# One transformer kernel: linear attention from one batch a step to two on 64x64 tiles, and first attention by heads

## The chip, the cores and the metric

The kernel runs on one core of a Trainium2 chip. The metric is the device time of one execution in microseconds (us). A core has five engines with programs of their own: TensorE (PE, matrix products), VectorE (DVE), ScalarE (ACT), GpSimd (POOL) and SyncE (SP, which here issues DMA transfers). They meet only at semaphores. SBUF has 128 partitions (rows); PSUM, where PE writes, has eight banks of 512 float32 per partition.

## What is computed

Six layers, with a residual and a norm around each, over 4 batches of 256 tokens of width 256: softmax attention with a memory term, a top-k layer, a mixture of experts, linear attention by the gated delta rule with its own gated feed-forward part, causal attention on a latent, a second mixture of experts. The change touches the first and the fourth. Cut to these:

```python
def _L0_attn_ref(x, Wq, Wk, Wv, memory, memory_norm, memory_weight):   # 32 query heads of 8 (4 groups x 8 heads)
    ...
    scores = jnp.einsum('bsqhd,bthd->bqhst', qh, kh) * scale
    probs = jax.nn.softmax(scores, axis=-1)
    a_dot = jnp.einsum('bqhst,bthd->bsqhd', probs, vh)
    ...
def _L1_attn_ref(x, ...):
    H, DK, DV = (32, 48, 96)
    def step(S, inp):                      # gated delta rule, token by token
        qt, kt, vt, gt, bt = inp
        S = S * jnp.exp(gt)[..., None, None]
        mem = jnp.einsum('bhk,bhkv->bhv', kt, S)
        delta = (vt - mem) * bt[..., None]
        S = S + jnp.einsum('bhk,bhv->bhkv', kt, delta)
        o = jnp.einsum('bhk,bhkv->bhv', qt * scale, S)
        return (S, o)
    ...
    h = rmsnorm(x, rms1_w)
    q = short_conv(h @ Wq, conv_q_w)       # likewise k and v; four taps, then silu; q and k normed
    g = -jnp.exp(A_log) * jax.nn.softplus(h @ Wa + dt_bias)
    beta = jax.nn.sigmoid(h @ Wb)
    o = gated_delta_rule(q, k, v, g, beta)
    o = rmsnorm(o, gnorm_w) * jax.nn.silu((h @ Wg).reshape(b, t, H, DV))
    h2 = x + o.reshape(b, t, VD) @ Wo
    ff = rmsnorm(h2, rms2_w)
    return h2 + jax.nn.silu(ff @ W1) * (ff @ W3) @ W2
```

## The kernel before

**Linear attention.** The delta rule is done by chunks. Within a chunk the tokens' corrections solve a unit-triangular system, and its inverse is built by doubling: 32x32 diagonal blocks by four levels (2, 4, 8, 16), then 64, then 128. A step takes one batch, four heads and two chunks of 128 tokens. A hardware loop over 8 head groups and 4 batches makes 32 steps, and two more drain the pipeline: a step's front (projections, convolution, gates, decay matrices, key products) is done for step i, its back (inversion, deltas, state, inner products) for step i-1, and the output projection for step i-2. PE does the pieces of all three in an order written out by hand in `gdn_pe`'s `step`: a half-level `level_y(n)`, something of the front, `level_z(n)`, and so on. After every half-level PE's result goes through VectorE (a mask or an addition, and L1599's 32x32 transposes) before the next can start. `y2`, `z2`, `w2`, `y3`, `z3` then join blocks of 32 to 64 and 128. The names in `L[...]` are semaphores; `ready(name)` waits for one. ACT evicts PSUM (L1349, L1350 the projections with the first tap, L1393 the transposed keys, L1440 the deltas), and applies Silu and Exp, whose tables it loads in between (L1323, L1370). VectorE does the other taps (L1579) and the state's products (L1678 onwards). POOL does masks, norm weights (L1492) and the inversion's first factors (L1518). SP streams each head group's weights ahead. Ahead of the loop POOL clears the buffers that hold padded heads or triangles (L1463).

PE works in tiles of its 128x128 array: a matmul on 32 rows and 32 columns uses one of 16 sub-arrays, and those on other rows and columns may run beside it. The 32x32 levels go over four such tiles, `q`, in turn:

```python
for u in range(U):
    for q in range(4):
        r = slice(BLK * q, BLK * q + BLK)
        ins = pe.matmul(bank[0][r, u * 16:(u + 1) * 16]..., Am[r, u, BLK * q:BLK * q + BLK], ...
```

**First attention.** A unit is one head and one group of 32 columns of a chunk; there are 128. A round issues for three units the scores (L290), whose row maxima VectorE takes (L475), for three units of six rounds ago the transposed scores (L328), whose exponent ACT takes (L406), and the values (L340) of three units before that. Three banks hold scores and three transposed scores.

**Around them** the gated feed-forward part of the linear layer goes over its 704 hidden columns in chunks of 88 (L1310 up, L1316 down).

Of the kernel before, what the change touches and what calls it, by code (L numbers as in the profile page):

```python
# [16 lines left out]
P = 128  # L17

B, S, D = 4, 256, 256
N = B * S  # L20
# [7 lines left out]
class Steps:  # L28
# [9 lines left out]
    def wait(self, alone=False):  # L38
        self.eng.wait_ge(self.sem, self.base + self.k)
        if alone:  # L40
            self.eng.sem_inc(self.passed, 1)
# [10 lines left out]
def build(nc, A, out, stages=6, start=0):  # L52
    ctx = ExitStack()
    with ctx:
# [6 lines left out]
        ARENA = 26 * 1024  # L61
# [15 lines left out]
        bank = [ctx.enter_context(nc.psum_tensor(f"bank{i}", [P, 512], F32)) for i in range(8)]  # L77
# [63 lines left out]
        def store_xT_act(act, layer):  # L141
            n = 0
            for half in range(2):
                for c in range(DC):
                    n += 1
                    act.wait_ge(xT_blocks, 4 * layer + n)
                    act.activation(x_T[:, c, half * 512:(half + 1) * 512], bank[4 + 2 * c + half][:, :],
                                   ACT.Copy).then_inc(xT_ready, 1)
# [10 lines left out]
        a0_wq = wk("a0_wq", [P, DC, QW])  # L159
        a0_wk = wk("a0_wk", [P, DC, QW])  # L160
# [11 lines left out]
        a0_neg = wk("a0_neg", [P, QC, N])  # L172
        neg_end, arena_at[0] = arena_at[0], neg_at
        PB = 6
# [5 lines left out]
        a0_ri = wk("a0_ri", [P, ST * NQ, HC])  # L180
# [15 lines left out]
        a0_qm_blocks = sem("a0_qm_blocks")  # L196
        a0_qm_ready = sem("a0_qm_ready")
# [4 lines left out]
        a0_o_blocks = sem("a0_o_blocks")  # L202
        a0_o_read = sem("a0_o_read")
# [7 lines left out]
        RU, LAG = 3, 6  # L211
        ROUNDS0 = -(-NU // RU) + LAG + 2

        def round_units(r):
            return [u for u in range(RU * r, RU * r + RU) if 0 <= u < NU]

        def chunks_ending(r):
            return [x for x in range(len(CHUNKS)) if end_of[x] - 1 in round_units(r)]

        def mem_tiles(r):  # L220
            return [t for t in (2 * r - 2, 2 * r - 1) if 0 <= t < NT]
# [15 lines left out]
        def attn0_pe(pe):  # L237
# [45 lines left out]
            def scores(u):  # L283
# [3 lines left out]
                if u >= RU:  # L287
                    pe.wait_ge(a0_max, u - RU + 1)
                for st in range(ST):
                    ins = pe.matmul(bank[u % RU][:, st * S:(st + 1) * S],  # L290
# [4 lines left out]
            def memory_dots(t):  # L295
                if t == 0:
                    pe.wait_ge(a0_elu_ready, 1)
                if t >= 3:
                    pe.wait_ge(a0_mem_read, t - 2)
                for c in range(QC):  # L300
                    ins = pe.matmul(bank[3 + t % 3][:, 0:NQ * MW], a0_elu[:, c, t * P:(t + 1) * P], a0_mem[:, c, :],
# [2163 lines left out]
```

## Time and profile before

| what | value |
|---|---|
| median of 3 runs | 2347.36 us (2345.61 to 2353.78) |
| profiled execution, its own time | 2346.24 us |
| span of its trace | 2344.5 us |
| mean granted clock of TensorE (1.00 is the full level) | 0.912 |
| first attention, from the start to | 234.6 us |
| linear attention before its loop | 458.2 to 496.9 us |
| its loop and the two drain steps | 496.9 to 1958.1 us |
| its feed-forward part | 1958.1 to 2056 us |

In the rows, a line number with an L is one of the kernel, the tile names come from the program (`arena` is a large shared SBUF buffer, `bank` PSUM), and a group of like instructions that follow each other is one row of a timeline, with its count.

### The profile page before, as it was taken

The numbers are of one execution on the slowest core, as the hardware profiler recorded it, in microseconds if no ns is written. First come the engines' busy times: TensorE is split into PE (matmuls) and PEld (weight loads), VectorE is DVE, ScalarE is ACT, GpSimd is POOL, SyncE is SP. The second block draws the span as 40 slices with busy tenths as digits, with TensorE's granted clock in tenths as the row PEclk, the third lists the DMA queues.
The fourth block names the chain that finished last, engine by engine and source line by source line (L and its number), as shares of the span: only waits on it lengthen the run. The fifth ranks groups of instructions, "written<-read, shape, count | busy, mean of one in ns | idle before, by whom it ended". The sixth has DMA issues, their size and how long they took to land.

```text
span 2344.5 us, 72614 instructions
## 1 busy us (share of the span) xinstructions
PE 1937.1 (83%) x29760; PEld 1445.6 (62%) x29760; DVE 1326.3 (57%) x3271; ACT 1026.6 (44%) x2064; POOL 551.4 (24%) x776
## 2 busy tenths in 40 slices
PE   6998219769889989889889889899898887988874
PEld 4665115457777777777677677677677763555532
DVE  2654674445765666666756756756656632144368
ACT  3345102344554554554554554544545523133345
POOL 3100100023323333333333233233233220010023
PEclk9999558969999999999999999999999977999798
DMA  3000201100000000000000000000000001000000
GB/s 71 1 2 16 59 0 34 47 2 0 0 20 7 0 20 7 4 17 7 11 10 7 20 0 7 20 0 7 20 0 7 0 2 37 0 1 1 1 0 18
DMA packets 50311, 28.22 MB, mean 12 GB/s; under 512 B 27166, under 2 KB 49486, under 8 KB 50254
## 3 DMA queue, kind: packets, MB, share of 16 engines
q1 hardware_dynamic: 50254, 27.43, 4.4%
q8 instruction: 40, 0.66, 0.1%
q14 instruction: 17, 0.14, 0.0%
HBM read 26.37 MB, written 1.05 MB: 12 GB/s over the span
## 4 chain that ended last, share of the span: by engine, by line
PE 54%; DVE 23%; issue 12%; ACT 10%; POOL 1%; DMA 0%; DVEq 0%; ACTq 0%; POOLq 0%; SPq 0%
DVE arena L1579 8%; PE bank L1141 4%; PE bank L1120 3%; PE bank L1061 3%; PE bank L1293 3%; PE bank L290 2%; PE bank L743 2%; PE bank L1078 2%; PE bank L1310 2%; PE bank L340 2%; ACT L1323 2%; PE bank L1259 2%; PE bank L1270 2%; PE bank L1109 2%; PE bank L1286 2%
## 5 line engine op out<-in xcount | busy, mean ns | idle before, releaser
L1579 DVE SCALAR_TENSOR_TENSOR arena<-arena 128x256 f32<-128x256 f32 x672 | 329.9, 539 | 5.7
L1498 POOL TENSOR_TENSOR arena<-arena,quadrant 128x1024 f32<-128x1024 f32 x33 | 66.1, 2004 | 592.8 <-DVE arena L1599 592.8
L1120 PE MATMUL bank<-arena 128*128 128x128 f32 x1024 | 149.0, 290 | 18.3 <-ACT arena L1393 18.3
L1091 PEld LDWEIGHTS bank<-arena 32*32 32x32 f32 x8448 | 85.9, 106 | 125.3 <-issue 125.2
L1091 PE MATMUL bank<-arena 32*32 32x16 f32 x8448 | 97.0, 181 | 65.1 <-DVE arena L1599 62.5
L1349 ACT ACTIVATE arena<-bank 128x256 f32<-128x256 f32 x224 | 88.6, 395 | 136.5 <-PE bank L1070 69.3
L1120 PEld LDWEIGHTS bank<-arena 128*128 128x128 f32 x1024 | 126.9, 195 | 24.5 <-ACT arena L1393 21.4
L1440 ACT ACTIVATE arena<-bank 128x384 f32<-128x384 f32 x99 | 48.7, 492 | 197.8 <-PE bank L1286 115.7
L1657 DVE TENSOR_TENSOR res<-res,bank 128x512 f32 (+1 forms) x34 | 23.4, 688 | 178.1 <-PE bank L1141 178.1
L475 DVE TENSOR_REDUCE arena<-bank 128x2 f32<-128x512 f32 x128 | 80.8, 686 | 68.1 <-PE bank L290 68.0
L1078 PE MATMUL bank<-g_wg,arena 128*128 128x384 f32 x256 | 117.7, 591 | 0.0
L1678 DVE TENSOR_TENSOR arena<-bank,arena 128x384 f32<-128x384 f32 x33 | 18.4, 558 | 164.7 <-PE bank L1279 164.7
L1141 PE MATMUL bank<-g_wo,arena 128*128 128x256 f32 x408 | 110.0, 408 | 1.1 <-ACT arena L1402 1.1
L1518 POOL TENSOR_TENSOR arena<-arena,minus_pairs 32x256 f32<-32x256 f32 x128 | 81.6, 638 | 121.5 <-DVE arena L1672 115.9
L1350 ACT ACTIVATE arena<-bank,arena 128x256 f32<-128x256 f32 x224 | 110.1, 492 | 0.0
L1103 PEld LDWEIGHTS bank<-arena 32*32 32x32 f32 x8448 | 87.7, 109 | 33.0 <-issue 29.4
L1103 PE MATMUL bank<-arena 32*32 32x16 f32 x8448 | 99.8, 183 | 3.9 <-DVE arena L1588 2.3
L1070 PE MATMUL bank<-x_T,g_wv 128*128 x384 | 100.0, 396 | 0.0
L406 ACT ACTIVATE arena<-bank 128x512 f32<-128x512 f32 x128 | 67.6, 598 | 58.7 <-PE bank L328 58.7
L2300 POOL TENSOR_TENSOR res<-res,arena 128x512 f32<-128x512 f32 x32 | 37.4, 1168 | 228.0 <-DVE arena L2288 228.0
L328 PE MATMUL bank<-arena 32*128 32x256 f32 x512 | 87.9, 410 | 0.0
L1323 ACT ACT_TABLE_LOAD x66 | 84.7, 1283 | 2.0
(362 smaller groups left out, 4620.4 us busy)
## 6 DMA issues: line engine op xcount, KB each, us to landing
g_wv<-in_g_wv SPq DMA_DIRECT2D x8, 384.0 KB, 3.5
g_wg<-in_g_wg SPq DMA_DIRECT2D x8, 384.0 KB, 4.0
g_wo<-in_g_wo SPq DMA_DIRECT2D x8, 384.0 KB, 3.2
arena<-in_f_w SPq DMA_DIRECT2D x3, 704.0 KB
m_wi<-in_m_wi SPq DMA_DIRECT2D x16, 128.0 KB, 2.2
g_wk<-in_g_wk SPq DMA_DIRECT2D x16, 96.0 KB, 2.4
g_wq<-in_g_wq SPq DMA_DIRECT2D x16, 96.0 KB, 2.5
m_stage<-in_m_wgT SPq DMA_DIRECT2D x8, 176.0 KB
```

The source lines that it names most:

```text
L328: ins = pe.matmul(bank[3 + u % RU][:, tc * S:(tc + 1) * S], a0_km[r, HC * c + hl, b * S + tc * P:b * S + (tc + 1) * P], a0_qm[r, x % 2, :] ...
L1070: ins = pe.matmul(bank[6 + m // 2][:, (m % 2) * S:(m % 2 + 1) * S], g3_wv[:, c, m * P:(m + 1) * P], h_T[:, c, bass.ds(b * S, S)], start=(c ...
L1078: ins = pe.matmul(bank[4 + st][:, 0:GV], hb[:, c, st * P:(st + 1) * P], g3_wg[:, c, :], start=(c == 0), stop=(c == DC - 1))
L1091: ins = pe.matmul(bank[0][r, u * 16:(u + 1) * 16].rearrange("p (b s) -> p b s", s=s), Am[r, u, BLK * q:BLK * q + BLK], TT_c[r, u, :].rearr ...
L1103: ins = pe.matmul(bank[1][r, u * 16:(u + 1) * 16], T_c[r, u, :], Yc[r, u, :], start=True, stop=True)
L1120: ins = pe.matmul(bank[dst + st][:, h * P:(h + 1) * P], src[:, h // 2, st * P:(st + 1) * P], kM[:, h, st * P:(st + 1) * P], start=True, st ...
L1141: ins = pe.matmul(bank[3][:, st * D:(st + 1) * D], oT[:, st, m, :], g3_wo[:, m, :], start=(m == 0), stop=(m == VC - 1))
L1323: act.add_instruction(mybir.InstLoadActFuncSet(name=nc.get_next_instruction_name(), engine=mybir.EngineType.Activation, act_func_set_id=6, ...
L1349: act.activation(x[:, m, PAD:], p, ACT.Copy)
L1350: ins = act.activation(y[:, m, :], p, ACT.Copy, scale=cwb[:, m0 + m, CS - 1:CS])
L1518: ins = pool.tensor_tensor(T_c[r, :, :], Am[r, :, BLK * q:BLK * q + BLK], minus_pairs[r, :].unsqueeze(1).to_broadcast([BLK, U, BLK]), ALU. ...
L1579: ins = dve.scalar_tensor_tensor(y[:, m, :], x[:, m, tap:tap + S], cwb[:, m0 + m, tap:tap + 1], y[:, m, :], ALU.mult, ALU.add)
```

## The change

Linear attention now takes two batches, four heads and four chunks of 64 tokens in a step; batch b stands on partitions 64b to 64b+63, and so the matmuls of deltas, states and inner products are on 64 rows (or 48) by 64 columns, one tile for each batch and half. The 64 to 128 join is gone; the recurrence over chunks has four terms instead of two. There are 16 steps and two drains, all written out: no hardware loop. Banks 0 to 3 belong to levels, deltas, states and inner products; banks 4 to 7 are a ring handed out in the order of `SLOTS`, where a piece waits for the piece of four places before to be read (`take`; the third word of an entry names the event that frees it). `after(engine, name, step)` waits for the event `name` of a step. A head group's weights come in three transfers instead of six. The residual is put into the new token order by eight DMAs, the layer's input is no longer transposed before its norm, and POOL clears less. The feed-forward part has chunks of 128 instead of 88, its first two weights are loaded early. First attention goes by heads: the four groups of a head together, with four score banks and three of transposed scores; the values of a head go four groups together. The last mixture's weights are staged in the arena, and the output goes in four transfers.

The diff, cut to what decides the order on the engines:

```diff
-RU, LAG = 3, 6
-ROUNDS0 = -(-NU // RU) + LAG + 2
...
-    for r in range(ROUNDS0):
-        for t in mem_tiles(r):
             memory_dots(t)
-        for i in range(RU):
-            for u in round_units(r)[i:i + 1]:
-                scores(u)
-            for u in round_units(r - LAG)[i:i + 1]:
                 scores_T(u)
-        for x in chunks_ending(r - LAG - 2):
-            outputs(x, r)
-        for u in round_units(r - LAG - 1):
             values(u)
...
+SB, TB, TLAG = 4, 3, 4
+HEADS0 = B * NH
+STEPS0 = HEADS0 + TLAG + 4
...
+    for h in range(STEPS0):
+        for u in units_of(h):
+            scores(u)
...
+            max_rows(x)
+        groups = groups_T(h)
+        for group in groups[:1]:
+            for u in group:
                 scores_T(u)
+        for u in units_of(h - TLAG - 1):
             values(u)
+        for group in groups[1:]:
+            for u in group:
+                scores_T(u)
...
-HG = 4
-    with pe.Fori(0, NG) as hg, pe.Fori(0, B) as b:
-        step(hg * B + b, hg, b, True, True, True)
-    step(NG * B, None, None, False, True, True)
...
+HG, CK, NC, NB = 4, 64, 4, 2
 NG = H // HG
+NI = NG * NB
...
+SLOTS = ("L0 0 D0, L1 0 D1, tv0 1 R0, tv1 1 R1, pk0 0 xk0, tv2 1 R2, tv3 1 R3, pk1 0 xk1, pq0 0 xq0, pq1 0 xq1, "
+         "pv0 0 xv0, pv1 0 xv1, pv2 0 xv2, tkk0 0 kd0, tkk1 0 kd1, oT0 2 oe0, oT1 2 oe1, oT2 2 oe2, oT3 2 oe3, "
+         "g0 1 gs0, g1 1 gs1, kk0 0 PT0, kk0 0 PT0, g2 1 gs2, tkq0 0 sqq0, g3 1 gs3, tkq1 0 sqq1, "
+         "kk1 0 PT1, kk1 0 PT1, ou0 2 res0, ou1 2 res1")
...
+def take(pe, name, i, k=0):
+    n = slot[name, i] + k
+    if n >= 4:
+        after(pe, *held[n - 4])
+    return bank_of(name, i, k)
...
+    for s in range(NI + 2):
+        i, j, k = s, s - 1, s - 2
+        front, back, outp = i < NI, 0 <= j < NI, 0 <= k < NI
...
+        def last_z():
+            after(pe, "Y2", j)
+            for u in range(U):
+                for b in range(NB):
+                    e, o = slice(CK * b, CK * b + BLK), slice(CK * b + BLK, CK * b + CK)
+                    ins = pe.matmul(bank[1][e, u * BLK:(u + 1) * BLK], Y2[o, u, :], W_c[o, u, :],
+                                    start=True, stop=True)
+            ins.then_inc(G["Z"], 1)
...
+                for b in range(NB):
+                    r = slice(CK * b, CK * b + CK)
+                    ins = pe.matmul(bank[2][r, h * DV:(h + 1) * DV], TTf[r, c * HG + h, :], R[r, c * HG + h, :],
+                                    start=True, stop=True)
+            ins.then_inc(G[f"d{c}"], 1)
...
+        if back:
+            level_y(3)
+        if front:
+            project("pv0", 4)
+        if back:
+            level_z(3)
+        if front:
+            project("pv1", 5)
+        if back:
+            last_y()
+        if front:
+            project("pv2", 6)
+        if back:
+            last_z()
+        if front:
+            tok_kq("tkk0", 0, 0)
+        if back:
+            deltas(0)
+        if front:
+            tok_kq("tkk1", 1, 0)
         if outp:
+            outputs_T(0)
+        if back:
+            outer(0)
         if outp:
+            outputs_T(1)
...
+        if front:
+            tok_kq("tkq0", 0, 1)
+        if back:
+            from_state(3)
+            gates(3)
+        if front:
+            tok_kq("tkq1", 1, 1)
+        if back:
+            deltas(3)
+        if front:
+            products(1)
+        if outp:
...
+            for m in range(VC):
+                spread(f"xv{m}", xv, yv, m, 4)
+            after(act, "yk1", i)
+            after(act, "e3", i - 2)
+            silu("siluk", lambda m: kq[i % 2][:, m, :, 0, :, :], yk, 2)
+        if back:
+            after(act, "Y", j)
+            for b in range(NB):
+                o = slice(CK * b + BLK, CK * b + CK)
+                ins = act.activation(Y2[o, :, :].rearrange("p u n -> p (u n)"), bank[0][o, :], ACT.Copy)
+            ins.then_inc(G["Y2"], 1)
+            after(act, "Z", j)
+            after(act, "TTd", j)
+            for b in range(NB):
+                e = slice(CK * b, CK * b + BLK)
+                ins = act.activation(TTf[e, :, BLK:CK], bank[1][e, :].rearrange("p (u n) -> p u n", u=U), ACT.Copy,
+                                     scale=-1.0)
+            ins.then_inc(G["TTf"], 1)
+            after(act, "o3", j - 1)
+            evict("d0", "dl0", dl[:, 0, :, :])
+            after(act, "s0", j)
+            act.activation(St[:, :, :, :].rearrange("p b m v -> p b (m v)"), ps[:, 0:2, 0:2 * DV], ACT.Copy)\
+                .then_inc(G["S0"], 1)
...
+            after(pool, "gs3", j)
+            pool.tensor_tensor(gt[:, :, :], gt[:, :, :], g3_gn[:, :].unsqueeze(1).to_broadcast([P, U, DV]),
+                               ALU.mult).then_inc(G["gtw"], 1)
+        if front:
+            after(pool, "A1", i)
+            after(pool, "kdc", i)
+            after(pool, "gtw", j)
+            after(pool, "Z", i - 1)
+            after(pool, "TTd", i - 1)
             for q in range(4):
                 r = slice(BLK * q, BLK * q + BLK)
+                st_.done(pool.tensor_tensor(W_c[r, :, :], Am[r, :, q % 2 * BLK:(q % 2 + 1) * BLK],
+                                            minus_pairs[r, :].unsqueeze(1).to_broadcast([BLK, U, BLK]), ALU.mult))
+            st_.wait()
+            pool.tensor_tensor(W_c[:, :, :], W_c[:, :, :], ident_blk[:, :].unsqueeze(1).to_broadcast([P, U, BLK]),
+                               ALU.add).then_inc(G["T1"], 1)
 def gdn_dve(dve):
...
+        if front:
+            conv_v((2,))
+        if back:
+            from_state(3)
+        if front:
+            for x in range(2):
+                matrices(x)
+                triangles(x)
```

**Place A, linear attention, the last exchange of 32 blocks (`last_y`, `last_z`).** PE before, first; then PE after, from the last `level_z` (L1131) over the last projections (L1099), `last_y` (L1147) and `last_z` (L1156) to the key transposes (L1218) and the first deltas (L1171):

```order
-L1209 MATMUL bank<-arena 32x32 x16
-L1141 MATMUL bank<-g_wo,arena 128x256 x3
-L1054 ISA
-L1221 MATMUL bank<-arena 32x32 x16
-L1228 MATMUL bank<-arena 32x32 x8
-L1141 MATMUL bank<-g_wo,arena 128x256 x3
```

```order
+L1131 MATMUL ps<-arena 32x16 x64
+L1099 MATMUL ps<-x_T,g_kqv 128x512 x2
+L1147 MATMUL ps<-arena 32x32 x32
+L1099 MATMUL ps<-x_T,g_kqv 128x512 x2
+L1156 MATMUL ps<-arena 32x32 x32
+L1218 MATMUL ps<-ident,arena 128x128 x4
+L1171 MATMUL ps<-arena 64x96 x8
```

Before, half an output projection (L1141) stood between the two halves of the exchange; now it is a value projection, and twice the tiles. On ACT, after: the copies of the value blocks (L1404, L1405), the table load and Silu of the keys (L1409), then the evictions Y2 (L1492), TTf (L1498) and of the first deltas (L1504):

```order
+L1404 ACTIVATE arena<-ps 128x2x256
+L1405 ACTIVATE arena<-ps,g_cw 128x512
+L1409 ACT_TABLE_LOAD
+L1409 ACTIVATE arena<-arena 128x2x4x64 x2
+L1492 ACTIVATE arena<-ps 32x512 x2
+L1498 ACTIVATE arena<-ps 32x16x32 x2
```

Y2's eviction moved behind the copies of the last value block and the keys' Silu; before, two evictions of outputs stood ahead of it.

**Place B, the end of a step.** PE after: `from_state(3)` (L1209), gate 3 (L1240), query transposes (L1218), the last deltas (L1171), key products (L1230), outputs (L1259), inner products (L1198):

```order
+L1209 MATMUL ps<-arena 64x96 x16
+L1240 MATMUL ps<-g_wg,x_T 128x384 x2
+L1218 MATMUL ps<-ident,arena 128x128 x4
+L1171 MATMUL ps<-arena 64x96 x8
+L1230 MATMUL ps<-arena 64x128 x16
```

VectorE after, in the same place: a term of the state (L1740), the third convolution's last block (L1672), `from_state(3)` (L1729 to L1733), and the eight products of keys (L1755), A0, PT0, A1, PT1 by pairs; PT0 frees the bank that gate 3 takes:

```order
+L1740 TENSOR_TENSOR arena<-arena,ps 128x384
+L1672 SCALAR_TENSOR_TENSOR arena<-arena,g_cw 128x512 x3
+L1729 TENSOR_TENSOR arena<-ps,arena 128x2x2x96
+L1732 TENSOR_TENSOR arena<-arena 128x384
+L1733 TENSOR_TENSOR arena<-ps,arena 128x2x2x96
+L1755 TENSOR_TENSOR arena<-ps,arena 128x4x64 x8
```

The gates moved from the levels to the end of the step, and each now takes a ring bank.

**Place C, first attention on PE.** Before, a round: scores (L290) and transposed scores (L328) in turn, then values (L340). After, a step of one head: scores (L314), transposes of maxima and outputs (L335, L368), transposed scores of the first three groups (L347), the values of a head (L359):

```order
-L290 MATMUL bank<-arena 128x256 x2
-L328 MATMUL bank<-arena 128x256 x2
-L290 MATMUL bank<-arena 128x256 x2
-L328 MATMUL bank<-arena 128x256 x2
-L340 MATMUL bank<-arena 32x256 x6
```

```order
+L314 MATMUL ps<-arena 128x256 x8
+L368 MATMUL ps<-ident,arena 128x128 x2
+L335 MATMUL ps<-ident,arena 128x128 x2
+L347 MATMUL ps<-arena 128x256 x6
+L359 MATMUL ps<-arena 32x256 x8
```

The four groups' scores now follow each other, and so do the values.

## Rows read from the trace of the kernel before

**Rows 1.** Windows of linear attention: before its loop, loop, feed-forward part.

```profile
core 0: us, PE busy (x) PEld busy (x) DVE busy (x) ACT busy (x) POOL busy (x), PEclk, DMA share, GB/s
458.15:496.88 38.73, 16.90 (x68) 14.44 (x69) 9.88 (x27) 16.58 (x34) 8.92 (x20) 0.50 0.00 0
496.88:1958.08 1461.20, 1294.47 (x25804) 1043.50 (x25805) 901.75 (x2176) 742.67 (x1545) 453.78 (x580) 0.95 0.03 9
1958.08:2056.00 97.92, 90.34 (x279) 49.23 (x280) 23.77 (x54) 15.27 (x24) 0.00 (x0) 0.94 0.03 6
```

**Rows 2.** PE's timeline of a steady step: start, duration, instruction [idle ahead].

```profile
1035.30 0.72 PE L1091 MATMUL bank<-arena 32*32 32x16 f32 x64 [1.86 <-DVE arena L1599]
1035.95 1.56 PE L1078 MATMUL bank<-g_wg,arena 128*128 128x384 f32 x4
1037.34 1.04 PE L1109 MATMUL bank<-ident,arena 128*128 128x128 f32 x8
...
1038.98 1.98 PE L1128 MATMUL bank<-arena,upto 128*128 128x512 f32 x4
1040.89 0.73 PE L1091 MATMUL bank<-arena 32*32 32x16 f32 x64
...
1049.36 0.69 PE L1209 MATMUL bank<-arena 32*32 32x32 f32 x32 [0.80 <-DVE arena L1599]
1049.99 1.56 PE L1141 MATMUL bank<-g_wo,arena 128*128 128x256 f32 x6
...
1054.00 1.14 PE L1237 MATMUL bank<-arena 64*64 64x64 f32 x16
...
1057.98 1.13 PE L1259 MATMUL bank<-arena 128*128 128x96 f32 x8 [0.20 <-ACT arena L1435]
...
1077.57 0.72 PE L1091 MATMUL bank<-arena 32*32 32x16 f32 x64 [1.93 <-DVE arena L1599]
1078.21 2.49 PE L1078 MATMUL bank<-g_wg,arena 128*128 128x384 f32 x4
```

**Rows 3.** Windows around a step's idle stretch, and in the first drain step.

```profile
1075.30:1078.70 3.40, 1.47 (x68) 1.01 (x67) 3.29 (x10) 3.37 (x7) 0.00 (x0) 1.00 0.00 0
1078.70:1082.10 3.40, 3.40 (x12) 2.29 (x10) 2.67 (x8) 1.67 (x4) 0.00 (x0) 0.50 0.00 0
...
1897.90:1918.30 20.40, 15.18 (x564) 13.06 (x554) 6.87 (x16) 3.69 (x9) 4.58 (x3) 0.50 0.02 4
```

**Rows 4.** ACT's groups by line and shape: busy us, mean ns.

```profile
L1370 ACT ACT_TABLE_LOAD x32 | 41.1, 1283 | 0.6
...
L1393 ACT ACTIVATE arena<-bank 128x512 f32<-128x512 f32 x64 | 34.7, 595 | 0.4
```

**Rows 5.** Groups of VectorE and POOL by line and shape.

```profile
L1579 DVE SCALAR_TENSOR_TENSOR arena<-arena 128x256 f32<-128x256 f32 x672 | 329.9, 539 | 5.7
...
L1678 DVE TENSOR_TENSOR arena<-bank,arena 128x384 f32<-128x384 f32 x33 | 18.4, 558 | 164.7 <-PE bank L1279 164.7
...
L1518 POOL TENSOR_TENSOR arena<-arena,minus_pairs 32x256 f32<-32x256 f32 x128 | 81.6, 638 | 121.5 <-DVE arena L1672 115.9
...
L1492 POOL TENSOR_TENSOR arena<-arena,g_gn 128x768 f32<-128x768 f32 x34 | 55.6, 1634 | 78.6 <-DVE arena L1610 78.6
```

**Rows 6.** VectorE's timeline in first attention, two rounds' row maxima.

```profile
203.60 1.89 DVE L475 TENSOR_REDUCE arena<-bank 128x2 f32<-128x512 f32 x3 [1.04 <-PE bank L290]
207.02 1.89 DVE L475 TENSOR_REDUCE arena<-bank 128x2 f32<-128x512 f32 x3 [1.53 <-PE bank L290]
```

**Rows 7.** PE's timeline in the latent attention: scores on four row tiles in turn.

```profile
2093.08 0.63 PE L1903 MATMUL bank<-arena 32*128 32x256 f32 x8
```

**Rows 8.** POOL's timeline ahead of the loop.

```profile
489.56 6.99 POOL L1463 MEMSET arena<- 128x1024 f32 x14
```

**Rows 9.** PE's groups of the feed-forward part.

```profile
L1310 PE MATMUL bank<-x_T,arena 128*88 128x512 f32 x128 | 56.9, 607 | 0.8 <-ACT x_T L952 0.8
...
L1316 PE MATMUL bank<-arena 88*128 88x256 f32 x128 | 27.9, 380 | 1.5 <-DVE arena L1741 1.5
```

**Rows 10.** The page's instruction queue: packets, MB, share of 16 engines.

```profile
q8 instruction: 40, 0.66, 0.1%
```

**Rows 11.** PE's timeline in the loop's first pass.

```profile
522.65 0.31 PE L1103 MATMUL bank<-arena 32*32 32x16 f32 x8 [0.65 <-issue]
```

More of the change, by code:

```diff
@@ L1139, in outputs @@
[L1139 to L1150 removed]
+                    ins.then_inc(G[f"z{n}"], 1)
@@ new lines, in inner @@
+                def inner(c):
+                    after(pe, f"dl{c}", j)
+                    if c:
+                        after(pe, f"X{c - 1}", j)
+                    else:
+                        after(pe, "X3", j - 1)
+                    for h in range(HG):
+                        for b in range(NB):
+                            r = slice(CK * b, CK * b + CK)
+                            ins = pe.matmul(bank[3][r, h * DV:(h + 1) * DV], PT[j % 2][r, c * HG + h, :],
+                                            dl[r, c % 2, h, :], start=True, stop=True)
+                    ins.then_inc(G[f"o{c}"], 1)
@@ new lines, in from_state @@
+                def from_state(c):
+                    after(pe, f"Sa{c - 1}" if c > 1 else "S0", j)
+                    for i_ in range(2):
+                        for m in range(2):
+                            for b in range(NB):
+                                for hh in range(2):
+                                    r = slice(KP * hh, KP * hh + KP)
+                                    ins = pe.matmul(bank[hh][CK * b:CK * b + CK, (2 * i_ + m) * DV:(2 * i_ + m + 1) * DV],
+                                                    kq[j % 2][r, m, c, i_, b, :], St[r, b, m, :], start=True, stop=True)
+                    ins.then_inc(G[f"e{c}"], 1)
@@ L1151, in outputs_T, with outputs @@
+                def outputs(x):
+                    pe.wait_ge(g3_wout, 16 * (k // 2 + 1))
+                    after(pe, "oe3", k)
+                    p = take(pe, f"ou{x}", k)
+                    for a in range(2):
                         for m in range(VC):
-                            ins = pe.transpose(bank[2 + st][:, m * P:(m + 1) * P], og[:, st, m * P:(m + 1) * P],
-                                               ident[:, :])
-                    ins.then_inc(L["oTb"], 1)
+                            ins = pe.matmul(p[:, a * D:(a + 1) * D], oT[:, 2 * x + a, m, :], g3_wo[:, m, :],
+                                            start=(m == 0), stop=(m == VC - 1))
+                    ins.then_inc(G[f"ou{x}"], 1)
@@ L1231, in step @@
                 if outp:
                     outputs(1)
-                if back:
-                    ready("z2s")
-                    pe.sem_inc(pe_passed, 1)
-                    for u in range(U):
-                        ins = pe.matmul(bank[0][0:64, u * 64:(u + 1) * 64], Am[64:P, u, 0:64], TTf[64:P, u, 64:P],
-                                        start=True, stop=True)
-                    ins.then_inc(L["y3"], 1)
-                if front:
-                    ready("kd")
-                    ready("sq")
-                    products("QK", 4, qS, 0)
@@ L1399, in step @@
[L1399 to L1410 removed]
+                    after(act, "eq", i - 1)
```

1499 lines of the change are left out of this document (756 added, 743 removed), and 13 rows, old and new, of tables (EVENTS, LOOP_SEMS).

## The prediction

> **What bounds the kernel now.** I read the windows of the linear-attention layer first [rows 1]: the columns to compare are TensorE's (PE) with the other engines'. In the loop, 1461.2 us of the span, PE is busy for 1294.5 (89%), VectorE (DVE) for 901.8, ACT for 742.7, POOL for 453.8. So PE sets the pace, with the places at which it waits. From one second level to the next it is 42.3 us here (1077.57 - 1035.30 [rows 2]); over the whole loop, less some 65 us for the two drain steps, 1461.2 us are 43.6 us for each of 32 steps, so two batches cost 87.1 us, 77 of them busy. PE's timeline over one step [rows 2] gives the price of each kind of matmul; a float32 matmul stands there as two records, a transpose as one. The one long wait of the step is in front of the second level: 1.86 us, for VectorE's 32x32 transposes. Third, the windows around that wait [rows 3]: in the stretch behind it the granted clock is 0.50, the lower level (1.2 GHz), for 3.4 us, and the gates and transposes issued there take longer: the gate 2.49 us where the step before has 1.56 [rows 2], with the transposes 1.7 us lost. In the first drain step, where PE has gaps, the clock is 0.50 for 20 us.
>
> **A new step: PE's work.** One new step does two batches. Records at the full-clock prices of rows 2, start to start:
> - Eight half-levels (four y, four z), of 128 records 32x16 each where a step had 64; by the row at 1035.30, 0.65 us for 64, so 1.30 each: 10.4 us.
> - 28 projection and 4 exponent records of 512 columns; the exponents row has 4 in 1.91 us, 0.478 each: 15.3.
> - 16 gate records of 384 columns at 1.45/4: 5.8. 24 output records of 256 columns at 1.50/6: 6.0.
> - 40 transposes 128x128 (values 12, keys and queries 16, outputs 12) at 1.04/8 and a start for each group: 5.4.
> - The last exchange within a block of 64, 128 records 32x32 at 0.63/32: 2.5.
> - The 64-row tiles, which the trace doesn't show in this form: deltas and inner products 128 records of 96 columns, state updates and reads 144 of 96, key products 64 of 128. One 96-column record alone I estimate at 0.10 us (a lone 64-column tile goes at 1.07/16 = 0.067, one of 96 columns on all rows at 0.13), 128 columns at 0.135. Without any overlap that is 35.8 us; with two tiles sharing fully in the deltas and inner products and four in the rest, 12.2. The nearest rows are the levels, four tiles at 0.010 a record, and the old exchange, two tiles at 0.020, both well below what a lone tile could do. So I stay near the low end: 0.060 for the pairs, 0.033 and 0.045 for the fours, and 0.1 for each of 16 changes of shape: 17.0.
>
> Together 62.4 us.
>
> **A new step: waits.** The order excerpts show the two main ones.
> - Last exchange (place A). Its second half needs Y2, evicted by ACT. Ahead of that on ACT stand the copies of the third value block (1.1 us, 128x512 at 0.595 [rows 4]), a table load of 1.28 [rows 4], the Silu of the keys (1.15) and the eviction (1.1); with hand-overs 4.8 us. PE has only the last projection to issue before, and that is what the copies wait for.
> - Gate 3 (place B) needs a ring bank; the next that comes free is PT0's. On VectorE that stands behind the rest of the third convolution (0.6), the three operations of from_state(3) (3 x 0.558 [rows 5]) and two products (0.7 each): 3.9 us after e3, and nothing is issued between.
> - The next step's first level needs V, behind POOL: the norm's weights (3.27, two of 1.634), four passes of 1.2 over twice the columns of a 0.638 one [rows 5], 1.08 for the identity, then 0.85 on VectorE. PE has 11.4 us of work there; 1.0 is left.
> - TTf's eviction 0.85, two ring slots of the transposed keys 1.6, the state copy before e3 0.95: 3.4.
>
> Sum 13.1 us. Three places leave PE idle long enough to look like the one of rows 3, and each costs some 2 us of half clock: 6. A step is 62.4 + 13.1 + 6 = 81.5; I use **81 us**. VectorE has 46 to 51 us of work in it (21 convolution taps of 128x512 instead of twice 21 of 128x256 at 0.539 [rows 5] are the largest part), ACT 33, POOL 25: not the bound; a wait that I didn't see costs at most what its engine has queued, 2 to 5 us.
>
> **The loop.** First step 42 (front alone), second 75, 14 at 81, one without a front 59, the last 17: 15 x 81 + 112 = 1327 us against 1461.2 [rows 1], **-134**.
>
> **The rest.**
> - First attention (place C). A round of three units takes 207.02 - 203.60 = 3.42 us [rows 6], and 128 units are 43 rounds, 147 us. A new step has four units: 16 score records at 0.063 [rows 7] 1.0, 16 transposed ones at 0.08, as three banks don't let all four go together, 1.3, values 1.0 (estimate by the same row), transposes and waits 0.8: 4.1 us, 32 steps 131. VectorE's four maxima (1.89 x 4/3 = 2.5 [rows 6]) stay under it. With some 4 us at the end: -20. Bounds: -40 without the waits, -5 if the fourth unit of a head always waits for an exponent.
> - Ahead of the loop POOL's memsets (7 us of its 9 before the first step [rows 8]) go, and the transposes of the layer's input (about 4.6 us of PE); eight small matmuls and two exponentials come, about 2: -10. Bounds 0 and -14, as the copies to the other token order, by DMA, hide or don't.
> - Gated FFN: eight chunks of 88 rows become six, so a quarter of 56.9 and of 27.9 us of PE goes [rows 9]: -21.
> - Four output transfers instead of one: +1.
>
> Sum -134 - 20 - 10 - 21 + 1 = -184, from the profiled execution's 2346.2 us: 2162. The median of the runs shown lies 1 us above that execution, so nothing is added: **2160 us**.
>
> **Rivals.**
> *Full clock.* If PE's idle stretches turn out shorter than the old one, the 6 us go: P = 75, loop 1237, 2070 us. For it: an old step falls once only, and recovers. Against it: three waits of over 1.8 us.
> *Half clock through the tail.* From deltas to output products PE has gaps everywhere, as in the drain step, where 15.2 us of busy PE in 20.4 left the clock at 0.50 [rows 3]. The tail has some 24 us of work; at half clock, less the waits that this swallows and the 6 counted, 6 more: P = 87, loop 1417, 2250 us.
> *The 64-row tiles don't share the array*, the other side: 35.8 instead of 17.0 us, P = 100, loop 1612, 2447 us; with half of it, P = 90.5, 2300. The change loses from P = 93 on (15P + 112 = 1461 + 50). Against it: the levels' four row tiles write one bank, and 64 of their records take 0.65 us [rows 2].
> The Trainium skill, "TensorEngine Tiling (Array Packing)", section Restrictions and Gotchas, says that different row tiles cannot access the same PSUM bank simultaneously. Deltas and inner products send both batches' row tiles into one bank, so by it their 128 records would go singly, 5 us more by the estimate above (0.10 for 0.060), P = 86; the trace of before has the levels' row tiles in one bank at 10 ns a record, and doesn't agree.
> *Starved of instructions.* The code of 18 steps is read once, without a loop. A step has 1600 records on PE and as many weight loads; if each 256 of these 3200 stop it for 0.65 us, the one pause without a releaser in the old loop's first pass [rows 11], that is 8 us: P = 89, 2280 us. Against it: most of the kernel before is unrolled too, and its instruction queue took 0.1% of the DMA engines' time [rows 10].
> The Trainium skill, "Runtime: NRT & Kernel Launch", section Instruction fetch mechanics, gives blocks of 256 instructions and calls the cost of their edges mostly hidden; by it this rival is nothing. No run shows it at this rate.
>
> **Chances.** The forecast 45%, full clock 25, half clock in the tail 17, tiles apart 8, starved 5. Faster means by over 0.3%, which is about what a measurement of this kernel tells from no change. Slower by as much needs P above 93, so the tiles apart, or two rivals together: 0.11; within 0.3%: 0.03; faster: 0.86. The forecast's own range, with attention and the pre-loop at their bounds, is 2120 to 2210. The full range reaches from the full clock with first attention at its bound (2040) to tiles that share half (2300), with the starved program inside; what is left out is tiles that don't share at all, two rivals of one side together, and half of what first attention may give beside a full clock, under 2 in 10.
>
> **What would show it.** The distance of two first levels 78 to 84 us; PE waiting for Y2's eviction, gate 3's bank and V for about 5, 4 and 1 us; clock 0.50 behind them and 1.00 elsewhere; 60 ns a record in the deltas; first attention 20 us shorter, the FFN 21. It is wrong if deltas go at 100 ns, if PE waits with no releaser at even distances, if VectorE is busy over 80% of a step, or if the clock is 0.50 for more than 10 us of one.

## The result and the profile after

The changed kernel takes 2257.42 us (median of 4 runs, 2250.51 to 2265.45) against 2346.49 for the kernel before beside it: a ratio of 0.9616, interval 0.9577 to 0.9656. The profiled execution took 2255.34 us, its span is 2253.6 and its mean granted clock 0.840 (before 0.912). It is faster, and in the range, but by 89 us where 186 were forecast.

By stage, read from PE's timelines of both traces (a stage begins with PE's first transpose for it, the loop with its first matmul):

| stage | before | after | change | forecast |
|---|---|---|---|---|
| first attention | 235.0 | 232.9 | -2.1 | -20 |
| top-k layer, first mixture (to its last product group) | 213.8 | 207.6 | -6.2 | 0 |
| from there to the loop | 48.1 | 35.0 | -13.1 | -10 |
| loop and drains | 1461.2 | 1400.9 | -60.3 | -134 |
| gated feed-forward part | 96.2 | 79.6 | -16.6 | -21 |
| latent attention, second mixture, output | 290.2 | 297.6 | +7.4 | +1 |

The 6 us in layers that the change leaves alone, and most of the last 7, are stretches at the other clock level in the same work: the latent layer's first product group takes 14.02 us after and 7.13 before, the gate of the first mixture 4.14 and 6.97. First attention's 2 us lie ahead of its rounds, in projections that take 3.70 us after and 5.64 before. So the loop and first attention are what is to be explained: 74 and 18 us short of the forecast.

PE's timeline of a steady step after, the counterpart of [rows 2] (start, duration, instruction, idle ahead):

```profile
1023.61 1.26 PE L1120 MATMUL ps<-arena 32*32 32x16 f32 x128 [1.46 <-DVE arena L1870]
...
1025.60 1.35 PE L1131 MATMUL ps<-arena 32*32 32x16 f32 x82
1028.03 0.83 PE L1131 MATMUL ps<-arena 32*32 32x16 f32 x46 [1.08 <-issue]
1028.79 3.75 PE L1099 MATMUL ps<-x_T,g_kqv 128*128 128x512 f32 x4
...
1034.47 0.78 PE L1131 MATMUL ps<-arena 32*32 32x16 f32 x70
1036.37 0.67 PE L1131 MATMUL ps<-arena 32*32 32x16 f32 x58 [1.12 <-issue]
1036.96 1.98 PE L1099 MATMUL ps<-x_T,g_kqv 128*128 128x512 f32 x4
...
1061.81 1.92 PE L1156 MATMUL ps<-arena 32*32 32x32 f32 x64 [4.94 <-ACT arena L1492]
...
1073.39 0.88 PE L1171 MATMUL ps<-arena 64*64 64x96 f32 x16
1074.20 1.56 PE L1240 MATMUL ps<-g_wg,x_T 128*128 128x384 f32 x4
...
1091.81 2.90 PE L1240 MATMUL ps<-g_wg,x_T 128*128 128x384 f32 x4 [4.04 <-DVE arena L1755]
...
1107.76 1.26 PE L1120 MATMUL ps<-arena 32*32 32x16 f32 x128 [1.46 <-DVE arena L1870]
```

The three waits that the prediction walked to are there, at their places and nearly at their sizes: the last exchange behind Y2 4.94 us (4.8 said), gate 3 behind PT0 4.04 (3.9), the next first level 1.46 (1.0). New to me are the places in the middle of a half-level, at which PE stops "<-issue": no engine had anything to hand over. And behind the first stop the four projection records take 3.75 us, where 1.98 is the full clock's price and that of the four behind the second stop; gate 3 takes 2.90 where the gate ahead takes 1.56. The granted clock (the last column but two) is at its lower level in three stretches of this step: at the first levels, behind the wait for Y2, and behind gate 3's.

```profile
1025.60:1032.47 6.87, 5.79 (x133) 3.14 (x132) 1.92 (x4) 0.00 (x0) 0.67 (x1) 0.51 0.02 5
...
1059.80:1070.04 10.24, 7.99 (x114) 6.42 (x116) 0.66 (x1) 4.46 (x9) 0.32 (x1) 0.51 0.09 38
...
1090.30:1097.10 6.80, 5.29 (x34) 3.68 (x38) 1.36 (x5) 0.00 (x0) 0.00 (x0) 0.51 0.00 0
```

Together that is some 24 us, with PE (the second number) busy for 19 of them.

The first levels follow each other at 84.15 us here; from 685.70 to 1702.46 twelve steps take 1016.8 us, 84.7 each. PE's waits over the loop, after (us in total, times, longest):

```profile
PE ps L1156 <- ACT arena L1492: 75.5, 16, 4.9
PE ps L1240 <- DVE arena L1755: 60.5, 15, 4.0
PE ps L1131 <- issue: 40.6, 47, 2.1
PE ps L1120 <- DVE arena L1870: 33.1, 16, 7.3
PE ps L1171 <- DVE arena L1732: 25.8, 16, 1.7
PE ps L1248 <- ACT arena L1438: 16.6, 26, 0.7
PE ps L1209 <- DVE arena L1740: 15.2, 15, 1.0
PE ps L1120 <- issue: 8.8, 22, 0.8
...
PE ps L1099 <- issue: 7.1, 3, 2.8
```

With one of 0.6 the "issue" rows are 57.1 us, 3.6 a step. Where PE has nothing but levels to do, in the drain, these stops show a pace:

```profile
1793.02 0.30 PE L1131 MATMUL ps<-arena 32*32 32x16 f32 x7 [1.21 <-issue]
...
1796.76 0.30 PE L1120 MATMUL ps<-arena 32*32 32x16 f32 x7 [0.33 <-issue]
...
1800.70 0.40 PE L1131 MATMUL ps<-arena 32*32 32x16 f32 x14 [0.46 <-issue]
...
1804.72 0.40 PE L1120 MATMUL ps<-arena 32*32 32x16 f32 x14 [0.57 <-issue]
```

They stand 3.74 to 4.02 us apart, whatever the other waits in between, and 128 matmul records apart (14 + 114 in the later ones), so 256 instructions with their weight loads. The row of the page that answers to [rows 10], and that of the DMA queues from 1790 to 1814 us, say what these are:

```profile
q8 instruction: 229, 3.75, 0.7%
...
q8 instruction: 7, 0.11, 1.9%
```

229 packets of instructions instead of 40, and in the drain seven of them in 24 us. In the trace these start 3.6 to 4.1 us apart, and each of the six stops from 1793.02 to 1812.21 ends 1.3 to 1.5 us after a packet of its own is in. From 600 to 1700 us the kernel before brings no such packet, the changed one 164.

In first attention VectorE's maxima, the counterpart of [rows 6], are 14.41 us apart for three heads (163.88 to 178.29), 4.80 us a head; before, four units took 4/3 x 3.42 = 4.56:

```profile
163.88 2.48 DVE L500 TENSOR_REDUCE arena<-ps 128x2 f32<-128x512 f32 x4 [1.21 <-PE ps L314]
...
178.29 2.49 DVE L500 TENSOR_REDUCE arena<-ps 128x2 f32<-128x512 f32 x4 [1.21 <-PE ps L314]
```

PE in the same stretch: scores 16 records, then 12 transposed, then the values:

```profile
161.10 1.68 PE L359 MATMUL ps<-arena 128*32 128x256 f32 x16
162.72 1.17 PE L314 MATMUL ps<-arena 32*128 32x256 f32 x16
...
172.41 1.09 PE L359 MATMUL ps<-arena 128*32 128x256 f32 x16
173.43 1.17 PE L314 MATMUL ps<-arena 32*128 32x256 f32 x16
174.44 1.15 PE L347 MATMUL ps<-arena 32*128 32x256 f32 x12
175.51 1.68 PE L359 MATMUL ps<-arena 128*32 128x256 f32 x16
177.13 1.17 PE L314 MATMUL ps<-arena 32*128 32x256 f32 x16
```

Scores are 1.0 us as forecast, transposed ones 0.09 a record (1.44 for 16; 1.3 forecast), but the values 1.62 (1.0 forecast). Not in every head, though: in one of three the same 16 records, in the same order, take 1.02 (172.41 to 173.43). ScalarE's exponents (L427, three to a row, 0.6 each) tell the two apart:

```profile
161.09 1.57 ACT L427 ACTIVATE arena<-ps 128x512 f32<-128x512 f32 x3 [2.06 <-PE ps L347]
...
169.72 1.57 ACT L427 ACTIVATE arena<-ps 128x512 f32<-128x512 f32 x3 [1.71 <-PE ps L347]
```

For the values at 161.10 the last unit's exponent is the first of the row at 161.09. Taken one by one, the records of three groups start within 0.03 us there, those of the fourth 0.63 us behind. For the values at 172.41 the last exponent is in at 171.29, and all four groups start within 0.04 us. So the 0.6 us is a wait for the last unit's exponent; PE is busy with the other three groups meanwhile, and so it stands in no row as idle time.

### The profile page after: what moved, and what is told of

Its sections match the earlier page's. It is cut to its first block and busy times, and to the rows that moved or that the text cites. A ratio compares the mean times of both kernels' runs of the same rounds, so it can differ in the third digit from the quotient of the medians.

```text
span 2253.6 us, 65926 instructions
## 1 busy us (share of the span) xinstructions
PE 1696.2 (75%) x29484; PEld 1111.0 (49%) x29484; DVE 1155.6 (51%) x2245; ACT 751.2 (33%) x1397; POOL 493.9 (22%) x420
## 3 DMA queue, kind: packets, MB, share of 16 engines
q8 instruction: 229, 3.75, 0.7%
## 5 line engine op out<-in xcount | busy, mean ns | idle before, releaser
L1672 DVE SCALAR_TENSOR_TENSOR arena<-arena,g_cw 128x512 f32<-128x512 f32 x336 | 287.5, 910 | 12.9 <-ACT arena L1405 12.9
L1099 PE MATMUL ps<-x_T,g_kqv 128*128 128x512 f32 x448 | 264.4, 722 | 11.5 <-issue 7.1
L1404 ACT ACTIVATE arena<-ps 128x512 f32<-128x512 f32 x112 | 66.9, 598 | 411.6 <-PE ps L1099 411.6
L1240 PE MATMUL ps<-g_wg,x_T 128*128 128x384 f32 x256 | 119.8, 598 | 60.5 <-DVE arena L1755 60.5
L1120 PEld LDWEIGHTS ps<-arena 32*32 32x32 f32 x8192 | 85.4, 113 | 111.5 <-DVE arena L1870 46.4
L1131 PE MATMUL ps<-arena 32*32 32x16 f32 x8192 | 101.8, 188 | 41.7 <-issue 40.6
L1099 PEld LDWEIGHTS ps<-x_T,g_kqv 128*128 128x128 f32 x448 | 88.6, 218 | 85.6 <-issue 80.1
L1131 PEld LDWEIGHTS ps<-arena 32*32 32x32 f32 x8192 | 90.7, 117 | 79.1 <-issue 77.4
L1120 PE MATMUL ps<-arena 32*32 32x16 f32 x8192 | 93.9, 186 | 46.2 <-DVE arena L1870 33.1
L1729 DVE TENSOR_TENSOR arena<-ps,arena 128x384 f32<-128x384 f32 x48 | 26.6, 554 | 173.9 <-PE ps L1209 173.7
L500 DVE TENSOR_REDUCE arena<-ps 128x2 f32<-128x512 f32 x128 | 80.2, 686 | 57.7 <-PE ps L314 57.4
L1171 PE MATMUL ps<-arena 64*64 64x96 f32 x1024 | 71.9, 293 | 32.4 <-DVE arena L1732 27.5
L1240 PEld LDWEIGHTS ps<-g_wg,x_T 128*128 128x128 f32 x256 | 50.8, 220 | 90.8 <-issue 72.0
L1259 PE MATMUL ps<-g_wo,arena 128*128 128x256 f32 x384 | 92.5, 392 | 3.1 <-ACT arena L1420 2.2
L1755 DVE TENSOR_TENSOR arena<-ps,arena 128x256 f32<-128x256 f32 x128 | 45.2, 416 | 93.1 <-PE ps L1230 93.1
L2449 POOL TENSOR_TENSOR res<-res,arena 128x512 f32<-128x512 f32 x32 | 37.4, 1170 | 232.9 <-DVE arena L2437 232.9
L427 ACT ACTIVATE arena<-ps 128x512 f32<-128x512 f32 x128 | 67.4, 598 | 62.4 <-PE ps L347 62.4
```

The costliest lines, as they stand in the source:

```text
L427: act.activation(a0_pT[:, u % PB, :], bank[SB + t_slot[u] % TB][:, :], ACT.Exp).then_inc(a0_probs, 1)
L500: dve.tensor_reduce(a0_qtok[:, b * ST:(b + 1) * ST, c * P + g * GR + HC * DH + hl], bank[s_slot[u] % SB][:, :].rearrange("p (a n) -> p a n ...
L1099: ins = pe.matmul(p[:, :], g3_kqv[:, c, blk * P:(blk + 1) * P], h_T[:, c, i % 2 * 512:(i % 2 + 1) * 512] .rearrange("p (c b t) -> p b c t" ...
L1120: ins = pe.matmul(bank[0][r, u * 16:(u + 1) * 16].rearrange("p (b s) -> p b s", s=half), Am[r, u, q % 2 * BLK:(q % 2 + 1) * BLK], V_c[r, u ...
L1131: ins = pe.matmul(bank[1][r, u * 16:(u + 1) * 16], W_c[r, u, :], Yc[r, u, :], start=True, stop=True)
L1171: ins = pe.matmul(bank[2][r, h * DV:(h + 1) * DV], TTf[r, c * HG + h, :], R[r, c * HG + h, :], start=True, stop=True)
```

## The experiments

The theory after this reading: the step is what the prediction has, plus a feed of PE's instructions of 256 in about 3.8 us, which the levels outrun; and every wait, the feed's too, costs again through the clock behind it. Rivals: the waits don't add up, since another chain holds the step; unrolling costs at every block of instructions, not only where PE outruns it; the stops belong to the levels themselves.

**ScalarE's order.**

```diff
-for m in range(VC): spread(f"xv{m}", xv, yv, m, 4)
-silu("siluk", ...)
-Y2 evicted
+spread("xv0", ...); silu("siluk", ...); spread("xv1", ...)
+Y2 evicted
+spread("xv2", ...)
```

> ScalarE's order changed alone: the keys' Silu right after the first value block's copies, Y2's eviction ahead of the third block's copies. Theory (waits and what they do to the clock): the 4.94 us before the last exchange go, and with them the half-clock stretch behind it, about 2 us: 7 us a step, 15 steps, -104, about 2155 us. Rival 1 (the clock doesn't change): -74, about 2183 us. Rival 2 (another chain bounds the step, so the wait comes back before gate 3 or the next first level): less than 2 us a step, above 2230 us.

2145.18 us; ratio to the kernel before 0.9132 (0.9091 to 0.9172). Steps between 600 and 1700 us take 74.9 to 79.4, some 77.2 on average, 7.5 less than the changed kernel's. PE's timeline at the place:

```profile
1010.53 1.99 PE L1099 MATMUL ps<-x_T,g_kqv 128*128 128x512 f32 x4
1012.45 1.20 PE L1156 MATMUL ps<-arena 32*32 32x32 f32 x64
1013.58 0.66 PE L1218 MATMUL ps<-ident,arena 128*128 128x128 f32 x4
1014.94 0.89 PE L1171 MATMUL ps<-arena 64*64 64x96 f32 x16 [0.70 <-ACT arena L1501]
```

No wait stands ahead of the exchange, which takes 1.20 us instead of 1.92, the deltas 0.89 instead of 1.55. Of the 7.5 us 4.9 were the wait; the rest was clock (granted 0.91 from 800 to 1600 us, against 0.86). Both rivals fall for this wait.

**VectorE's order.** A0 and PT0 went ahead of `from_state(3)`, the third convolution's last part behind it.

```diff
-conv_v((2,)); from_state(3); A0, PT0, A1, PT1
+A0, PT0; from_state(3); conv_v((2,)); A1, PT1
-"... cc yv0 yv1 yv2 A0 PT0 A1 PT1 ..."
+"... cc yv0 yv1 A0 PT0 yv2 A1 PT1 ..."
```

> VectorE's order changed alone: A0 and PT0 ahead of from_state(3), the third convolution's last block behind it. Theory: gate 3's wait of 4.04 us falls to under 0.6, its half-clock stretch (about 1.8 us) goes with it: 5.4 us a step, -81, about 2176 us. Rival 1 (clock unchanged): -54, about 2203 us. Rival 2: the last deltas or the next first level wait instead: above 2235 us.

2251.56 us, 0.9557 (0.9519 to 0.9596): nothing gained that could be told from the changed kernel's 0.9616. The edit did not do what it was meant to do. The events of an engine are numbers in the order of that table, and `conv_v((2,))` issues all three of yv0, yv1 and yv2, so the number that gate 3 waited for as PT0 was that of the second of the three blocks (yv1). The row said so: gate 3 waited 50.6 us in 15 waits, up to 3.4, for L1672, the convolution. Run together with the first order it was no better:

> Both orders. Theory: the gains add, 12 us a step, about 2075 us, and PE's waits without a releaser stay (57 us over the loop) or grow, as PE gives its instruction feed less time. Rival (one chain of VectorE and POOL holds the step): no more than the better of the two alone.

2142.28 us, 0.9115 (0.9073 to 0.9157), as ScalarE's order alone. With the table in the order of issue ("A0 PT0 yv0 yv1 yv2"):

> The order of VectorE again, now with the events A0 and PT0 counted ahead of the third convolution (in the run before gate 3 still waited for the convolution, 3.4 us, because the event's number was that of a convolution). Theory: gate 3's wait falls from 4.04 to about 0.5 us and its half-clock stretch goes: 5.4 us a step, about 2176 us. Rival (the step is held by VectorE or POOL): the wait comes back elsewhere, above 2235 us.

2177.51 us, 0.9257 (0.9222 to 0.9291), where the theory said 2176. Gate 3's row in the waits:

```profile
PE ps L1240 <- DVE arena L1755: 7.8, 15, 0.5
```

From 60.5 us to 7.8, 53 us gone, and the time fell by 80. Again the difference is clock (0.90 from 800 to 1600 us against 0.86).

**The kernel before, unrolled.** The hardware loop of PE, ACT, POOL and VectorE written out (PE's lines; the others alike):

```diff
-with pe.Fori(0, NG) as hg, pe.Fori(0, B) as b:
+for hg, b in ((hg, b) for hg in range(NG) for b in range(B)):
     step(hg * B + b, hg, b, True, True, True)
```

> The kernel before with its linear-attention loop written out for PE, ACT, POOL and VectorE, nothing else changed. Theory (PE's instructions come at about 128 records in 3.8 us, and PE stops only where it wants more): the old step has 800 records in 43.6 us, so within 10 us of 2346, with less than 10 us of PE waits without a releaser. Rival (every edge of a block costs about 0.65 us, wherever it falls): 6 edges a step, 32 steps, +130 us, about 2475 us.

2401.69 us, 1.0231 (1.0177 to 1.0285): slower by 51 us, and so neither's number. Its waits have the new kind:

```profile
PE bank L1103 <- issue: 16.1, 21, 1.5
...
PE bank L1091 <- issue: 8.8, 9, 2.0
...
PE bank L1120 <- issue: 1.1, 3, 0.4
```

26 us in 33 stops, all in and around the levels. The length of a step goes with the clock and not with its own stops: those of 42.1 to 42.4 us hold stops of 0.3 to 1.1 us and no time at the lower level, one of 49.2 holds no stop and 17 us of it. Over 31 steps the lower level has 174 us here and 89 in the kernel before. 33 stops are far from a fee at each of some 200 blocks, so the rival falls; but my form of the theory was too mild, as it looked at the mean of a step. The old levels issue some 570 records between 1027.8 and 1049.4 us of the trace of before, 4.5 blocks or 17 us of feed in 21.6, near its pace but not above it; what holds up single blocks there stays open. The hardware loop was what kept this cost away: its kernel has 40 instruction packets in all [rows 10], this one 233.

**Half as many instructions.** Two neighbouring blocks of columns in every matmul of the levels, the same columns in all. This kernel leaves out the matrices of every second block (it takes its neighbour's), so its results are not the layer's: it shows times alone.

```diff
-for u in range(U): ... W_c[r, u, :], Yc[r, u, :]
+for u in range(0, U, 2): ... W_c[r, u, :], Yc[r, u:u + 2, :]
```

> The changed kernel with two columns blocks joined in every matmul of the levels: the same columns, half as many instructions (512 records fewer a step). Part of the computation is changed: every second block is multiplied with its neighbour's matrix, so that the levels' results are others. Theory (instruction feed): PE's waits without a releaser fall from 57 us to under 15, half-levels take about 0.9 us instead of 1.26, and the half-clock stretch behind the first ones goes: 3.6 + 3 + 1 us a step, about 2140 us. Rival (the waits are not the feed but the levels' own hand-overs): the waits stay at 40 us or more, about 2200 us from the shorter half-levels alone.

2062.78 us, 0.876 (0.8727 to 0.8793): a larger gain than the theory's 2140. Steps take 72.5 us, and none of the eleven longest rows of PE's waits from 470 to 1950 us, down to 7.9 us, is "issue". The half-level:

```profile
1033.05 0.75 PE L1120 MATMUL ps<-arena 32*32 32x32 f32 x64 [1.46 <-DVE arena L1872]
1033.73 0.87 PE L1141 MATMUL ps<-ident,arena 128*128 128x128 f32 x6
1034.54 0.75 PE L1132 MATMUL ps<-arena 32*32 32x32 f32 x64
1035.22 1.99 PE L1099 MATMUL ps<-x_T,g_kqv 128*128 128x512 f32 x4
```

The projections behind the first levels, 3.75 us in the changed kernel, take 1.99, though the wait for V ahead of them stands unchanged at 1.46; the granted clock is 1.00 from 1033.05 to 1053.50. Of the 12.2 us a step 3.6 are the stops, 8 x 0.5 the shorter half-levels, and what is left, some 4.5, is the clock at the levels. So the feed cost about 8 us of the step of 84.7, and the rival (the levels' own hand-overs) falls.

**All three orders.** The two orders, and on POOL the inversion's first factors (W) ahead of the norm's weighting:

```diff
-gt weighted by the norm, then W_c
+W_c, then gt weighted by the norm
```

> ScalarE's order and the corrected order of VectorE, and on POOL the inversion's first factors ahead of the weighting by the norm. Theory: the three waits go (4.94, 3.5, 1.46) with their half-clock stretches: 77.2 us with ScalarE's order alone becomes 77.2 - 5.4 - 2.5 = 69 us a step, about 2025 us. Waits without a releaser grow, as 48 us of feed (12.5 blocks of 128 records at 3.85) come close to the step: up to 2060 us. Rival (VectorE's chain at the end of a step holds it): above 2110 us.

2038.76 us, 0.8667 (0.8629 to 0.8705), 13% below the kernel before and 10% below the changed one (2038.76/2257.42): the best version here. Steps take 70.2 us (eleven, 69.0 to 72.2). At gate 3 and the first level:

```profile
1065.45 1.53 PE L1240 MATMUL ps<-g_wg,x_T 128*128 128x384 f32 x4 [0.52 <-DVE arena L1758]
...
1077.44 1.26 PE L1120 MATMUL ps<-arena 32*32 32x16 f32 x128
```

The stops of the feed are as before (its largest row 38.6 us). With the half instructions on top, which again shows times alone:

> The three orders together with half the instructions in the levels (which changes the levels' results as in the run with half the instructions). Theory (the feed costs its own waits and the clock behind them, beside the other waits): a step goes from 70.2 by the 3 us of waits without a releaser, 8 x 0.51 us of shorter half-levels and 2 to 4 us of clock, to about 60 us, time about 1885 us. Rival (with the other waits gone VectorE's chain through the levels takes the feed's place): above 65 us a step, above 1960 us.

1860.98 us, 0.7942 (0.7919 to 0.7965), 59.5 us a step, better than the theory's 60 and 1885. With the waits gone the instructions taken out are worth 10.7 us a step, nearly as much as the 12.2 with them there: what VectorE's chain takes in its place is a row of 13.6 us in the whole loop.

**First attention.** The values in turn over the four groups:

```diff
-for u in units: for tc in range(ST): matmul(bank[7][group g of u], ...)
+for tc in range(ST): for u in units: matmul(bank[7][group g of u], ...)
```

> First attention alone: a head's values issued group by group in turn (four column tiles after each other) instead of both halves of one group. Theory (tiles share the array only where neighbours in the queue are on different tiles): 16 records fall from 1.65 us to about 0.6, 32 heads, -25 to -33 us, about 2228 us. Rival (column tiles on the same 128 rows never share): 1.65 us stays, within 8 us of 2257.

2261.05 us, 0.961 (0.9572 to 0.9647), as the changed kernel. The theory falls:

```profile
166.84 1.17 PE L314 MATMUL ps<-arena 32*128 32x256 f32 x16
167.84 1.15 PE L347 MATMUL ps<-arena 32*128 32x256 f32 x12
169.64 1.07 PE L374 MATMUL ps<-arena 128*32 128x256 f32 x16 [0.66 <-ACT arena L442]
```

The values take 1.0 us, but behind a wait of 0.66 for an exponent, together what they took before. With the groups in turn the last unit's exponent is needed at the fourth record and not at the thirteenth, so the wait that was hidden behind the other three groups now shows as idle time (14.9 us in 20 waits). The tiles share the array in either order, as the head at 172.41 of the changed kernel does. With the banks exchanged, three for scores and four for transposed ones:

> First attention alone: values in turn as in the run before, and three banks of scores with four of transposed scores instead of four and three, so that the transposed scores of a head go together. Theory (the three transposed banks and the exponents behind them set the pace of a head, 4.80 us): about 4.2 us a head, -15 to -20 us, about 2240 us. Rival (the maxima of VectorE hold the score banks): a head takes 4.8 us or more, 2255 us or above.

2301.3 us, 0.9787 (0.9733 to 0.9841), slower than the changed kernel: the theory falls. The values no longer wait for exponents, but the scores' fourth unit now waits for a maximum:

```profile
166.16 1.12 PE L314 MATMUL ps<-arena 32*128 32x256 f32 x4 [0.76 <-DVE arena L515]
```

26.1 us in 30 such waits. So the four score banks do what they are there for, and the exchange trades one wait for another; what the wait for the exponents alone is worth it doesn't show. What would make a head take less than 4.8 us stays open: issuing the values later, when the last exponent is in, was not tried.

## Why the prediction came out as it did

- **PE's work of a step** (62.4 us). High by 5: the 64-row tiles were to take 17.0 us and take 12.0. A group of 16 delta records takes 0.81 us (1073.39 to 1074.20), 0.051 a record, half of the 0.10 that I had estimated for one alone; in the trace they start in pairs, the two of a pair 0.007 us apart, the pairs some 0.08. So the rival that the tiles don't share is out. Both batches' tiles write one bank in these rows, so the Trainium skill's rule against that ("TensorEngine Tiling (Array Packing)", section Restrictions and Gotchas), by which the deltas would go singly, does not hold for them.
- **The waits** (13.1 us). Right: 14.6 with a releaser, the three large ones within 0.5 us each. One of 1.63 us, the second deltas behind from_state(2), was not on the list. For V the number was luck: the terms given add up to 10.0 us, less than the 11.4 of PE's work beside them, and 1.0 does not follow from them.
- **The clock** (6 us). Low: 84.7 less 57.4 of work, 14.6 and 3.6 of waits leaves 9, and half of the 19 us that PE is busy at the lower level is 9.5. In its kind it was right, and the runs with changed orders show it: 53 and 75 us of waits taken away gave 80 and 112. But the forecast counted three places like that of rows 3 and listed only two waits of over 1.8 us; the third stretch lies at the first levels, where the wait for V and the feed's stops are. Its own sign of being wrong, more than 10 us of a step at 0.50, came out at some 24.
- **The feed.** This is the step that failed. I had it as a rival, "Starved of instructions", at 8 us a step, and gave it 5%, as something instead of the forecast. It came on top of it, and its other sign, waits with no releaser at even distances, is there. That the price came out about the same, 3.6 us of stops and some 4.5 of clock, is luck: the rival had 12.5 stops of 0.65 us and no clock, the loop shows fewer than five stops a step. The argument against it, that most of the old kernel is unrolled too, was no argument: those parts issue few instructions in a microsecond, and the one place that issues many stood in the loop, whose 40 packets [rows 10] told nothing of a loop written out. The Trainium skill's sentence that a block's edge is mostly hidden ("Runtime: NRT & Kernel Launch", section Instruction fetch mechanics) holds for the tail of the step, where four packets come from 1057.7 to 1107.8 and the rows show no such stop, and not for the levels. Without these 8 us, 15 steps would have given about 2135 (an estimate): the work that was put too high hid a part of this miss.
- **The ends of the loop.** 42.4 us for the first step (42 said), but 85.4 for the second (75) and 88.4 for the last two (76): 23 us more. In the second PE waits 7.26 us for V, as no outputs lie ahead of it, and the granted clock is 0.78. In the last two the bare levels stop for the feed (5.2 us in seven stops), one transpose waits 6.0, and the clock is 0.70.
- **First attention** (-20). Failed as well: -2.1, which is a clock difference ahead of it. The price of the values was right, 1.02 us where nothing is waited for; what was missing is the wait for the last unit's exponent in two of three heads, 0.60 and 0.66 us in the heads from 161.10 to 172.41, some 0.4 a head on the mean or 13 of the 18 us (an estimate). The prediction had this wait as a bound, "-5 if the fourth unit of a head always waits for an exponent", and not in its sum. Where the rest goes stays open; moving the wait (the values in turn) or trading it (the banks exchanged) gained nothing.
- **Ahead of the loop** -13 (-10 said), **feed-forward part** -16.6 (-21 said; its 96 + 96 records take 43.6 and 23.9 us): the first within its bounds, the second 4 short, the cause of which was not looked for.

Sum of the misses: loop 74 (steps 51, ends 23), attention 18, the rest 2; 2162 + 94 = 2256. The single largest is the pace at which instructions arrive.

## What to carry to other kernels

Before a loop is written out, count what PE issues in its densest stretch: here 128 matmuls with their loads came in about 3.8 us, and small tiles that take 10 ns each outrun that at once, while a loop that stays resident does not pay it. When a wait is costed, add what the clock loses behind it: here a wait of 5 us was worth 7.5. When evictions and table loads stand in one queue, what PE waits for next goes first: three changes of order, with no work removed, gave 219 us. And where several tiles run side by side, a wait of one of them need not show as idle time: compare the same group of records where it is long and where it is short.

## What the runs showed of the hardware

- Where PE has only levels to do, its instructions come at 256 (128 matmul records with loads) in 3.74 to 4.02 us, one packet of the instruction queue for each such block.
- In the levels a 32x16 matmul costs what a 32x32 one does: 64 records in 0.65 us [rows 2] and, with twice the columns, 64 in 0.68 (1033.05 to 1033.73).
- Column tiles over the same 128 rows share the array, whether a group's four records stand together (16 records in 1.02 us, 172.41 to 173.43) or the groups alternate (1.00, 169.64 to 170.64 of that run).
